# Attention with a ring of six quarters: exponentials over two quarters of the sources at a time, copies of turned probabilities dealt out by step

## The edit

- Two neighbouring quarters of a head lie side by side in the ring, and `exponentiate` takes both in one instruction of 128 x 1024: 32 instead of 64. The sums have two parts for each head instead of four.
- The ring holds 6 quarters instead of 5. To make room, `hidden`, `hidden_a`, `hidden_b`, `post_a` and `post_b` lie in the ring's memory.
- Of the 64 copies of turned blocks ScalarE made 27; it now makes 35, and their number by step is uneven (from 0 to 4).
- The order on ScalarE follows a cycle of four steps: four, two, two and no exponentials. The first turns and copies are ordered anew, and `sum_parts` comes one step earlier.

```diff
-CHUNKS_KEPT = 5
+CHUNKS_KEPT = 6
...
-        sums, sum_all = sb("sums", [P, QUADS, QUAD, CH]), sb("sum_all", [P, TT, HEADS])
+        sums, sum_all = sb("sums", [P, QUADS, QUAD, 2]), sb("sum_all", [P, TT, HEADS])
...
-        ring = sb("ring", [P, CHUNKS_KEPT, QUAD, BANK])
+        scores_kept = ExitStack()
+        ring = sb("ring", [P, CHUNKS_KEPT // 2, QUAD, WIDE], scope=scores_kept)
+        scores_kept.close()
+        hidden = sb("hidden", [P, TT, HID])
+        hidden_a, hidden_b = (sb(n, [P, MC, ROWS], F32R) for n in ("hidden_a", "hidden_b"))
+        post_a, post_b = (sb(n, [P, KC, ROWS], F32R) for n in ("post_a", "post_b"))
+        past_ring = sb("past_ring", [P, PAST_RING])
...
         def copied_by_act(n):
-            return (0, 2) if n < LAST_SCORED else (0,)
+            if n == 0:
+                return (2, 3)
+            if n < LAST_SCORED:
+                return ((1, 3), (0, 2, 3), (0, 1, 2, 3), (0,))[n % CH]
+            return ((), (3,), (3,), (0, 2), (0, 2))[n - LAST_SCORED]
         def copied_by_dve(n):
-            return (1, 3) if n < LAST_SCORED else (1, 2, 3)
+            return tuple(i for i in range(QUAD) if i not in copied_by_act(n))
+        def chunk(n, i):
+            return ring[:, n // 2 % (CHUNKS_KEPT // 2), i, n % 2 * BANK:(n % 2 + 1) * BANK]
...
             def turn_probs(n, i):
                 if step(n):
-                    pe.wait_ge(C_probs, place(n, i))
+                    pe.wait_ge(C_probs, place(n // 2, i))
...
             turn_probs(0, 0)
-            turn_probs(0, 1)
             score_round(LEAD_ROUNDS - 1)
-            turn_probs(0, 2)
-            turn_probs(0, 3)
+            for i in range(1, QUAD):
+                turn_probs(0, i)
             score_round(LEAD_ROUNDS)
...
+            def exponentiate(pair, i):
+                if pair < ROUNDS // 2:
+                    q, half = divmod(pair, 2)
+                    if half == 0:
+                        act.wait_ge(C_least, place(q * CH + CH - 1, i))
+                    here = ring[:, pair % (CHUNKS_KEPT // 2), i, :]
+                    act.activation(here, here, ACT.Exp, bias=least[:, q % 2 * QUAD + i, CH - 1:CH], scale=-1.0,
+                                   accum_out=sums[:, q, i, half:half + 1]).then_inc(C_probs, 1)
...
             exponentiate(0, 0)
             exponentiate(0, 1)
             copy_values(LAST)
-            copy_turned(0, 0)
             exponentiate(0, 2)
+            copy_turned(0, 2)
             exponentiate(0, 3)
-            copy_turned(0, 2)
-            for i in range(QUAD):
-                exponentiate(1, i)
+            copy_turned(0, 3)
+            exponentiate(1, 0)
+            exponentiate(1, 1)
             for n in C_STEPS:
                 if n > CH and n % CH == 1:
                     copy_context(n // CH - 1)
-                copy_turned(n, 0)
-                exponentiate(n + 1, 0)
-                copy_turned(n, 2)
...
+                if n % CH == 3:
+                    exponentiate((n + 1) // 2, 0)
+                    copy_turned(n, 0)
+                    copy_turned(n, 2)
+                    for i in range(1, QUAD):
+                        exponentiate((n + 1) // 2, i)
+                elif n % CH == 0:
+                    copy_turned(n, 1)
+                    exponentiate(n // 2 + 1, 0)
+                    copy_turned(n, 3)
+                    if n == 12:
+                        copy_context_rows(0)
+                    exponentiate(n // 2 + 1, 1)
+                elif n % CH == 1:
+                    copy_turned(n, 0)
+                    exponentiate(n // 2 + 1, 2)
+                    copy_turned(n, 2)
+                    copy_turned(n, 3)
+                    exponentiate(n // 2 + 1, 3)
                 else:
-                    for i in range(1, QUAD):
-                        exponentiate(n + 1, i)
+                    for i in range(QUAD):
+                        copy_turned(n, i)
...
+            copy_turned(0, 0)
+            mask_and_least(LEAD_ROUNDS - 1)
             copy_turned(0, 1)
-            mask_and_least(LEAD_ROUNDS - 1)
-            copy_turned(0, 3)
             mask_and_least(LEAD_ROUNDS)
             for n in C_STEPS:
                 if n == ROUNDS:
                     low_post(0)
-                for i in range(1, QUAD):
+                for i in range(QUAD):
                     copy_turned(n, i)
                 if n > CH and n % CH == 1:
                     finish_context(n // CH - 1)
                 mask_and_least(n + LEAD_ROUNDS)
-                if n % CH == CH - 1:
+                if n % CH == 2:
                     sum_parts(n // CH)
```

More of the change, by code:

```diff
@@ L66 @@
 POST = 9
-PAST_EARLY = 810
+PAST_EARLY = 842
 CH = 4
@@ L77 @@
 LEAD_ROUNDS = 5
-CHUNKS_KEPT = 5
+CHUNKS_KEPT = 6
+PAST_RING = 5120
 TURN_BANKS = 3
@@ L158, in build @@
         graph.close()
-        ring = sb("ring", [P, CHUNKS_KEPT, QUAD, BANK])
+        scores_kept = ExitStack()
[5 more added lines that the diff above has]
+        past_ring = sb("past_ring", [P, PAST_RING])
         probs = sb("probs", [P, 2, QUAD, BANK])
-        hidden = sb("hidden", [P, TT, HID])
         post, summed, contextTT, final = (sb(n, [P, TT, D]) for n in ("post", "summed", "contextTT", "final"))
@@ L170, in build @@
         w1_a, w2_a = sb("w1_a", [P, KC, HID], F32R), sb("w2_a", [P, MC, D], F32R)
-        hidden_a, hidden_b = (sb(n, [P, MC, ROWS], F32R) for n in ("hidden_a", "hidden_b"))
-        post_a, post_b = (sb(n, [P, KC, ROWS], F32R) for n in ("post_a", "post_b"))
         pq = ps("pq", [P, 2, WIDE])
@@ L590, in turn_probs @@
                     for k in range(BLK):
-                        last = turn(turn_bank(n, i)[:, k * P:(k + 1) * P], ring[:, n % CHUNKS_KEPT, i, k * P:(k + 1) * P])
+                        last = turn(turn_bank(n, i)[:, k * P:(k + 1) * P], chunk(n, i)[:, k * P:(k + 1) * P])
                     last.then_inc(C_T, 1)
@@ L676, in _ @@
                     project_values((s - 4) // 2)
-            score_round(0)
+            score_heads(0, range(QUAD))
             weigh(NT - 1, 1)
@@ L681, in _ @@
             project_values(LAST - 1)
-            score_round(1)
+            score_heads(1, range(QUAD))
             pe.wait_ge(E_bent, NT - 1)
@@ L1044, in _ @@
                     copy_context(n // CH - 1)
-                copy_turned(n, 0)
-                exponentiate(n + 1, 0)
-                copy_turned(n, 2)
[L1048 to L1052, removed]
-                else:
-                    for i in range(1, QUAD):
-                        exponentiate(n + 1, i)
+                if n % CH == 3:
[17 more added lines that the diff above has]
+                    exponentiate(n // 2 + 1, 3)
+                else:
+                    for i in range(QUAD):
+                        copy_turned(n, i)
                 if n == ROUNDS:
@@ L1233, in mask_and_least @@
                             dve.wait_ge(C_least, place(n - 1, i))
-                        dve.tensor_tensor_reduce(ring[:, n % CHUNKS_KEPT, i, :], score_bank(i), mask[:, q // KC, at], 1.0,
+                        dve.tensor_tensor_reduce(chunk(n, i), score_bank(i), mask[:, q // KC, at], 1.0,
                                                  least[:, slot, r - 1:r] if r else HIGHEST, ALU.add, ALU.min,
@@ L1244, in sum_parts @@
             def sum_parts(q):
-                dve.wait_ge(C_probs, place(q * CH + CH - 1, QUAD - 1))
+                dve.wait_ge(C_probs, place(2 * q + 1, QUAD - 1))
                 t, m = divmod(q, KC)
```

## The program it belongs to

```python
h = maximum(layernorm(x), 0); x = x + layer0(adj, h, W, attn)
h = maximum(layernorm(x), 0); x = x + layer1(h, h_target, adj, ...)

def layer1(...):                       # D = 256, H = 8 heads of HD = 32, T = S = 2048
    q = (ht @ Wq + bq).reshape(T, H, HD) / sqrt(HD)
    k = (hs @ Wk + bk).reshape(S, H, HD)
    v = (hs @ Wv + bv).reshape(S, H, HD)
    logits = where(edge_mask != 0, einsum('thd,shd->hts', q, k), NEG)
    probs = softmax(logits, axis=-1)
    ctx = einsum('hts,shd->thd', probs, v).reshape(T, D)
    ht = ht + ctx @ Wo + bo
    ht = layer_norm(ht, ln2_scale, ln2_bias)
    return ht + gelu(ht @ W1) @ W2
```

## The kernel as it stood

| what | value |
|---|---|
| median of 3 runs | 289.8 us |
| the profiled execution, its own time | 289.77 us |
| its span, slowest core (core 2) | 288.0 us |
| spans of the 8 cores | 285.1 to 288.0 us |
| PE / PEld busy | 272.8 us (95%) / 237.3 us (82%) |
| DVE / ACT / POOL busy | 242.8 us (84%) / 217.2 us (75%) / 72.0 us (25%) |
| granted TensorE clock of core 2 | 0.993 |
| `exponentiate` (L1000) | 64 of 128 x 512, 719 ns each |
| `mask_and_least` (L1234) | 64 of 128 x 512, median 747 ns (685 ns in the first quarter of a quad) |

### Its profile

How to read it: one execution, slowest core, us unless ns; L and a number is a source line. 1 busy time by engine, 2 the same in 40 slices (tenths; PEclk the granted TensorE clock), 3 DMA queues, 4 the chain that set the end, 5 groups by cost and what they waited for, 6 DMA issues and landing times.

```text
span 288.0 us, 6463 instructions; the slowest of 8 cores (285.1 to 288.0 us)
## 1 busy us (share of the span) xinstructions
PE 272.8 (95%) x2418; PEld 237.3 (82%) x2418; DVE 242.8 (84%) x538; ACT 217.2 (75%) x390; POOL 72.0 (25%) x109
## 2 busy tenths in 40 slices
PE   7899988999999999999999999999699899999886
PEld 6588868889999999999999999866466665778675
DVE  3788999999999989899898966788899999969332
ACT  3355599897988898888988996235989899897441
POOL 3123000431233203321133113142079930002020
PEclk9799999999999999999999999999999999999999
DMA  7997384662422443234323000000710000000001
GB/s 141 265 341 276 132 258 142 185 248 80 159 99 76 164 166 117 85 129 167 146 65 119 0 2 2 0 1 2 256 39 2 1 2 2 0 3 3 2 0 39
DMA packets 7649, 28.22 MB, mean 98 GB/s; under 512 B 1089, under 2 KB 3649, under 8 KB 5058
## 3 DMA queue, kind: packets, MB, share of 16 engines
q1 hardware_dynamic: 7618, 27.80, 29.0%
HBM read 27.54 MB, written 0.26 MB: 97 GB/s over the span
## 4 chain that ended last, share of the span: by engine, by line
PE 71%; DVE 14%; ACT 6%; issue 5%; POOL 2%; DVEq 0%; POOLq 0%
PE pa L526 27%; PE pq L430 8%; PE pq L617 7%; PE pt L430 6%; PE pa L634 4%; PE pt L558 4%; PE pt L572 4%; PE pa L578 3%; ACT ring L1000 3%; DVE ring L1234 2%; PE pa L750 2%; PE pq L459 2%; PE pa L430 2%; DVE edge_mask L1116 2%; DVE edge L1138 2%
## 5 line engine op out<-in xcount | busy, mean ns | idle before, releaser
L526 PE MATMUL pa<-proj_a,weight_a 128*128 128x256 f32 x256 | 74.9, 293 | 1.0 <-DVE weight_b L1145 0.7
L526 PE MATMUL pa<-proj_a,weight_b 128*128 128x256 f32 x256 | 72.4, 283 | 0.0
L526 PE MATMUL pa<-proj_b,weight_a 128*128 128x256 f32 x256 | 72.4, 283 | 0.0
L526 PEld LDWEIGHTS pa<-proj_a,weight_a 128*128 128x128 f32 x256 | 48.7, 190 | 3.3 <-issue 3.2
L526 PEld LDWEIGHTS pa<-proj_b,weight_a 128*128 128x128 f32 x256 | 48.8, 191 | 0.0
L526 PEld LDWEIGHTS pa<-proj_a,weight_b 128*128 128x128 f32 x256 | 48.7, 190 | 0.0
L1000 ACT ACTIVATE ring<-ring,least 128x512 f32<-128x512 f32 x64 | 45.7, 719 | 1.4 <-DVE least L1234 1.4
L1145 DVE TENSOR_TENSOR weight_b<-pq,weight_a 128x1024 fp32r<-128x1024 f32 x32 | 39.1, 1223 | 6.0 <-ACT weight_a L858 5.7
L385 POOL TENSOR_TENSOR brstd<-own_var,minus_half 128x1 f32<-128x1 f32 x16 | 8.8, 549 | 126.0 <-DVE own_var L1176 126.0
L430 PE MATMUL pq<-ident,edge 128*128 128x128 f32 x256 | 33.4, 273 | 2.5 <-ACT edge L879 1.4
L1234 DVE CUSTOM_DVE_ANT_0 ring<-pq,mask,least 128x512 f32<-128x512 f32 x48 | 33.2, 746 | 2.1 <-PE pq L617 1.7
(11 more groups left out here) (183 smaller groups left out, 533.5 us busy)
## 6 DMA issues: line engine op xcount, KB each, us to landing
adj_in<-in_adj SPq DMA_DIRECT2D x18, 1024.0 KB, 6.0
x_tile<-in_x SPq DMA_DIRECT2D x16, 128.0 KB, 3.2
w<-in_W SPq DMA_DIRECT2D x2, 1024.0 KB, 8.1
x_in_rows<-in_x SPq DMA_DIRECT2D x3, 512.0 KB, 8.4
x_in_rows<-in_x SPq DMA_DIRECT2D x2, 256.0 KB, 3.0
key_value<-in_Wkv SPq DMA_DIRECT2D x1, 512.0 KB, 9.7
last_rows<-in_late_rows SPq DMA_DIRECT2D x1, 512.0 KB, 6.5
w<-in_W SPq DMA_DIRECT2D x1, 256.0 KB, 5.3
```

Of the source, the lines that this page charges most:

```text
L526: last = pe.matmul(pa[:, t % 2, 0:D], weights[:, h, k * P:(k + 1) * P], rows[:, j, :], start=(j == 0 and i == 0), stop=(j == NT - 1 and i ...
```

## A guess before measuring

The prediction took TensorE to set the pace of the attention stage, so only its idling could be won: 1.9 us at two hitches, 0.5 us at the end, 0.5 us at the start. 289.8 - 2.9 = 286.9 us, range 285.0 to 289.6 us.

## Timing with the edit

New time over old: 1.0198, so slower.

| | before | after |
|---|---|---|
| median of the runs (4 each) | 289.9 us | 295.6 us |
| after over before | | 1.0198, 95% interval 1.0166 to 1.0230 |
| profiled execution: its time, span of the slowest core | 289.77, 288.0 us | 294.81, 293.0 us (core 3) |
| spans of the 8 cores | 285.1 to 288.0 us | 291.9 to 293.0 us |

The change costs 5.7 us, about 2%. One of the four runs before, of 310.5 us, fell into a slower state that this kernel shows now and then, and the ratio counts fast runs only. On the page of the kernel after, ScalarE's busy time fell from 217.2 to 213.6 us and VectorE's from 242.8 to 237.9 us, and TensorE's stayed as it was.

What follows compares the result with a forecast made beforehand.

Steps and rivals of the forecast that it cites:

- the sum of what TensorE can win: Attention stage: TensorE's idling at two hitches, the start and the last steps could be won, 2.9 us in all.
- What can be won is about 1.9 us at the two hitches: Steps that finish a context: TensorE waits there for late VectorE masks and a copy; about 1.9 us could be won.
- Perhaps 0.5 us at the start: First 8.8 us of attention: perhaps 0.5 of TensorE's 2.4 us idle won, despite a first exponential 0.43 us longer.
- 0.5 us in the last steps: Last attention steps: TensorE, busy 14.54 of 15.0 us beside ScalarE's 14.36 us, could win 0.5 us.
- The durations: Exponential of 1024 elements: 1.15 us against 1.44 us for two of 512; VectorE loses eight copies of 0.61 us, 4.9 us.
- the two terms: ScalarE's work: 9.2 us less for 32 wide exponentials, some 4 us more for eight copies taken over.
- the microseconds which ScalarE loses: ScalarE's 9.2 us saved on exponentials is not on the path as a whole, since TensorE's work stays the same.
- The way to the other side: Step before a new quad: ScalarE's four wide exponentials and two copies, about 5.5 us, delay TensorE's 4.07 us; about 291 us.

## Looking back

### Why the prediction was wrong

The prediction was 286.9 us with a range of 285.0 to 289.6 us, and a chance of 0.91 for within 2%; the changed kernel took 295.6 us against 289.9 us, 1.0198 of it (1.0166 to 1.0230). The direction was wrong; that the ratio lies just within 2% is luck. The step that failed is the sum of what TensorE can win (1.9 us at two hitches, 0.5 us at the start, 0.5 us at the end): the first two were not won, and the waits that the new orders make for TensorE (the main cause, below) were put at nothing.

**The main cause.** The change puts two pieces of work in the wrong place in an engine's order, and TensorE, which sets the pace, waits for each. First, where head 0 of every fourth step was copied by ScalarE, it is now copied by VectorE, behind four masks. Three PSUM banks serve the four heads of a step, so the turn of head 3 goes into the bank of head 0 and waits for that copy: 1.21 and 1.21 us, and 1.34 us in the first step without scores, where VectorE copies head 0 too. VectorE's third copy in the step ahead can account for an estimated 0.4 us of the 1.21 us at most (its masks start 1.55 us after their scores, before it was 1.16 us). With only the heads swapped, so that ScalarE copies head 0, and as many copies on each engine, the kernel took 293.3 us, and on a core with undisturbed clock the attention stage, from the fifth round of scores to the last weighing, was 3.3 us shorter (67.78 instead of 71.12 us). Second, at the start the fourth exponential stands behind a copy that itself waits for TensorE, and TensorE waits 1.82 us for it. With that exponential put ahead of that copy, and nothing else changed, the kernel took 293.9 us and the wait was 0.48 us. With both edits it took 290.9 us, 0.3% above the kernel before: they give back 4.8 of the 5.7 us, with the wide exponentials, the long ring and the uneven counts all kept. The Trainium skill states in "Perfetto Trace Analysis", section "Tensor Engine Instruction (MATMUL, LD_WEIGHTS)", that ScalarE and VectorE work strictly first in, first out; this trace agrees, as VectorE's copy started at 222.16 us, when its last mask ended, though the turn had been done since 220.9 us.

**"What can be won is about 1.9 us at the two hitches": failed.** A hitch is the step of 4.92 us between two rounds of scores, where others take 4.07 us. The prediction read it as VectorE being late, and took it away because VectorE loses copies. In the changed kernel the rounds of scores there are still 4.91 us apart, although VectorE idles 1.27 us ahead of the masks in between. The hitch is a chain: scores, four masks, the copy of head 1, and only then the turn of the context, which goes into head 1's bank (TensorE waits 0.54 us). In the kernel before, with head 1's copy alone moved to ScalarE, and one copy moved the other way in exchange, the rounds were 4.22 us apart and the time 289.2 us (0.9977, 0.9967 to 0.9988). The chain of waits named an engine that was late; whether it was late from load or from order could be read from its own timeline, and was not.

**"Perhaps 0.5 us at the start": failed, with the wrong sign.** The prediction counted VectorE's masks and 0.43 us for a longer first exponential and did not follow ScalarE's new order. The start lost 1.2 us on cores at the full clock. On others TensorE then fell to half its clock, and the start lost up to 2.6 us.

**"0.5 us in the last steps": right in size, but not by itself.** From the eleventh weighing to the last it takes 14.96 us instead of 15.43 us (core 1 after, core 3 before), and in 15 us near the end ScalarE is busy for 10.84 instead of 14.36 us. But 1.34 us were lost just ahead of this stretch, to a copy of head 0, and in the kernel with both edits, where that wait is gone, the stretch takes 15.22 us: 0.2 us are left of the gain.

**The durations: right for the single instructions.** The estimate for the wide exponential was 1.15 us and it took 1150 ns. The busy time of the exponentials fell by 8.9 us (45.7 to 36.8 us) where 9.2 us were forecast (32 x 0.29 is 9.3), and VectorE's by the forecast 4.9 us (242.8 to 237.9 us); ScalarE's as a whole fell by 3.6 us (217.2 to 213.6 us), not by the 5.2 us that the two terms give. The Trainium skill, "ScalarE: Activation LUTs", section "What ACT_TABLE_LOAD costs", gives about 280 ns + 0.833 ns for each element, from which an estimate for 1024 elements is 1133 ns: the trace agrees within 2%. Right too was that the microseconds which ScalarE loses are not on TensorE's path: with both edits and head 1's copy moved to ScalarE as well, the changed kernel took 289.3 us, no less than the kernel before with that copy moved alone (289.2 us), and its attention stage is 0.6 us longer (65.1 against 64.5 us).

**The way to the other side: wrong mechanism.** The prediction gave 291 us for ScalarE being late with the fourth wide exponential in the step before a new quad, with two copies in that step. ScalarE has one copy there, and in the trace that exponential ended at 220.8 us, 2.2 us before the turn of head 3 started (222.99 us). The turn waited for a bank. That a turn needs two things, its exponential and a free bank, was not in the sum at all.

**What stays open.** 0.8 us of the stage remain after both edits (66.47 against 65.68 us): 0.3 us around each of the three steps that end a quad, less 0.2 us won at the end. In such a step the trace shows TensorE waiting 0.20 us for ScalarE's copy of head 0, which stands behind an exponential; no run moved it. The two edits alone give back 1.8 and 2.3 us of the kernel's time and together 4.8 us; the 0.7 us between was not followed up, and the clock at the start and the time at which each core gets there both enter it. No run took the width of the exponentials or the ring back alone, so what each of them is worth by itself is not shown.

### What to carry to other kernels

When copies are dealt out anew between engines, write down for each turn which copy frees its bank, and what stands ahead of that copy in its engine's program; counts and busy times do not show it. A copy that frees the bank needed next belongs on the engine that is not in the middle of long work, and work that others wait for goes ahead of work that itself waits. When a chain names an engine as late, look for idle time of that engine just ahead of the late work: if it idled there, less load will not make it earlier.

### What the runs showed of the hardware

The wait of 1.8 us at the start of the attention changed TensorE's clock on some cores and not on others. Just behind it, the rows of core 3 and of core 1 of the changed kernel for 3.2 us (window, its us, busy us and instructions of PE, PEld, DVE, ACT, POOL, granted clock, DMA share, GB/s) are

```profile
203.60:206.80 3.20, 3.14 (x13) 1.31 (x14) 0.00 (x0) 2.00 (x5) 0.00 (x0) 0.51 0.98 261
```

```profile
204.40:207.60 3.20, 3.19 (x24) 2.02 (x24) 1.45 (x5) 2.51 (x4) 0.00 (x0) 1.00 1.08 238
```

The eight matmuls of a round of scores took 2.09 us in the first and 1.14 us in the second. The granted clock of 0.51 is the lower of two levels, 1.2 GHz. The Trainium skill, "TensorE: Matmul & The Clock Gate", Part 1, names 1.2 and 2.4 GHz as the two states, and the trace agrees. Cores 1, 5 and 7 kept the full clock through the same wait, and five cores did not, losing 0.6 to 1.3 us more up to the seventh round of scores. Over the three profiled kernels with this wait (the changed one, and two with other heads copied by ScalarE) 17 of 24 cores fell. Over the three with the wait cut to 0.48 us none of 24 fell at this place. In the kernel before, where TensorE waits 1.40 us there and 0.93 us one round later, none of 8 fell. Why the same wait spares some cores is not shown. The wait of 1.8 us instead of 0.48 us cost 1.3 us at the full clock (seventh round at 9.12 instead of 7.86 us) and up to 2.6 us with the fall (10.46 us), about twice as much, and in a kernel timed by its slowest of eight cores one core is enough.
